# Feed-forward with its dense and routed stages in one block, and attention whose rotary pairs are exchanged by DMA

## The chip, the core and the metric

The kernel runs on one core of a Trainium2 chip. A core has five engines that work beside each other, each through its own list of instructions in order: TensorE (PE; weight loads are shown as PEld), VectorE (DVE), ScalarE (ACT), GpSimd (POOL) and SyncE (SP), which here only issues DMA transfers. They meet through semaphores: an instruction waits until a semaphore has reached a count. The metric is the device time of one execution in microseconds; the time before is 3757.59 us, the median of three runs (3749.31 to 3757.67).

## The reference

A macaron layer on x of 16 x 512 tokens with 256 channels: half a feed-forward, attention, half a feed-forward, each behind a layer norm and added to x.

```python
x = x + 0.5 * ffn(layernorm(x))
x = x + attn(layernorm(x))
x = x + 0.5 * ffn(layernorm(x))

def ffn(x):                       # T = 8192 tokens, H = 256, F = 768, 64 experts
    shared = swiglu(x, shared_w1, shared_w2)
    w, idx = top_k(softmax(x @ wg.T), 8);  w = w / sum(w)
    # the entries of each expert in token order; the first 160 count, the rest are dropped
    buf[e, rank] = x[token]                       # 64 x 160 x 256
    out = swiglu per expert (buf, expert_w1[e], expert_w2[e])
    return shared + scatter_add(out * w)

def attn(x):                      # 16 heads of 16, latent of 32
    q, k, v = split(x @ c_attn_w.T + c_attn_b)
    q_lat, k_lat, v_lat = q @ q2l.T + b, k @ kv2l.T + b, v @ kv2l.T + b
    q_lat = q_lat * cos + rotate_half(q_lat) * sin     # rotate_half: (-odd, even) of each pair
    k_lat = k_lat * cos + rotate_half(k_lat) * sin
    att = softmax(causal((q_lat @ wqk.T + b) @ k_lat.T * 32 ** -0.5))
    return ((att @ v_lat) @ l2o.T + b).reshape @ cproj.T + b
```

Everything is fp32. Where full precision is wanted and single passes are to be used, a value is split in a high and a low part (fp32r) and the product is made of three terms: high x high, high x low and low x high.

## The kernel before

Five stages run one after the other, each in a block of its own with a barrier of all engines at its end: `ffn_dense` d1, `ffn_routed` r1, `attention` at, `ffn_dense` d2, `ffn_routed` r2.

**Dense.** 16 blocks of 512 tokens. Each block is normalised, transposed, multiplied up (L328, three terms), gated (ScalarE's silu at L389, VectorE's product at L507), multiplied down in four tiles of 128 tokens (L341) and added to half of x. Beside that the gates are computed and, for each expert, how many of its entries came before each token. Three tables go to memory for the routed stage: `xtab` (normalised rows with their gate weights), `cumtab` (running counts per tile of 128 tokens and expert, issued by SyncE at L254) and `cend` (the counts at the end of each tile). `cend` is written when all blocks are done.

**Routed.** 64 experts in 16 groups of four, with 160 places each: 128 and a tail of 32; the four tails of a group fill one more tile. For a group g, VectorE finds from `cend` which tile of tokens each place falls in (`tiles_of`, L861 to L869), GpSimd gathers the rows of `cumtab` (L694), VectorE counts within the tile and has the token (`tokens_of`, L876), GpSimd gathers the rows of x (L704), TensorE transposes them (L740 and the tail's L747) and ScalarE copies them to `xT`. Then come, expert by expert, up (L762), down (L772) and the transposition back (L781, L782), and GpSimd adds the weighted rows to the result in memory. The weights of an expert (2304 KB) are loaded by SyncE into one of four slots, as soon as the expert that held the slot is done. The counts are loaded in two parts: those of the first eight experts and the tails ahead of everything (from L646 of the code), the rest (`cend_all`) behind the first group's weights.

**Attention.** 16 batches of four quarters (four heads each): 64 quarters. A quarter of the program has eleven slots, and in each slot TensorE has one bank of scores and what the tables put there: `MAX_AT` (products whose only use is the maximum of each row, for a later quarter), `LATENT_AT` (the latents of K and Q, and the product with Wqk), and `BATCH_AT` (what comes once a batch: transposes of x, v, transposes of y, the projection). These results go through a ring of `RING` = 5 banks in the order of the tables; a bank is filled again when its taker has read it. Two more banks hold scores, one the weighted sum.

The rotation needs, beside a latent, the same latent with the partners of each pair exchanged. Pairs lie on neighbouring partitions. Before, TensorE computes K's exchanged latent from exchanged weights (`latk_s`, six passes at L1272 as for `latk`), and for Q the exchange is put in the weights of the product: `qk` is two products, with `rot_qc` (L1275) and with `rot_qs` (L1276). VectorE makes `rot_kc`, `rot_qc` and `rot_qs` (L1565), ScalarE `rot_ks` (L1383). GpSimd multiplies `rot_ks` by the sines (`k_sin`, L1462) and adds (`k_add`, L1467). ScalarE rounds the high part of K (`k_hi`, L1403) and of Q (`q_hi`, L1397), GpSimd subtracts for K's low part (`k_lo`, L1472), VectorE for Q's (L1545). SyncE puts these parts in `stacks`, twelve transfers of 128 KB per quarter (`stack`, L1194), and two rows of maxima (`shift`, L1201). A quarter's latents are made three quarters ahead (`AHEAD`).

What sets the order: each engine walks all slots of all quarters in the tables' order, and waits for the counts of its operands. SyncE has in a quarter q the rows of maxima of q + 1 and then the twelve transfers of q + 3:

```python
                    if in_quarter(q + 1):
                        shift(q + 1)
                    if in_quarter(q + AHEAD):
                        stack(q + AHEAD)
```

## Time and profile before

| | us |
|---|---|
| median of 3 runs | 3757.59 |
| the profiled execution | 3754.21 |
| its span | 3752.1 |
| PE busy | 3510.4 (94%) |
| DVE busy | 1778.0 (47%) |
| POOL busy | 1262.0 (34%) |
| ACT busy | 1215.2 (32%) |

The profile is of one execution. Its span is 2.1 us under the time of that execution. The stages lie in it like this: dense to 519, routed to about 1251, attention to about 2486, dense to 3008, routed to the end. Busy shares are means over all of these; what an engine does in one stage is read from windows. PE's time in a row is modelled from its pipeline, so the time between the starts of two rows tells what one costs.

### The profile page before, as it was taken

The page shows a single profiled execution, that of the slowest core. Times are in us where ns is not written, and L with a number is a line of the kernel's source. Part 1 is how long each engine was busy: PE and PEld are TensorE (multiplying, and loading weights), DVE is VectorE, ACT ScalarE, POOL GpSimd, SP SyncE. Part 2 cuts the span into 40 slices and gives each one's busy share as a digit, 9 for nine tenths or more (in the row PEclk, how much of TensorE's full clock was granted, in tenths as well). Part 3 has the DMA queues.
Part 4 walks back from the last instruction along what each step waited for, and adds up shares of the span by engine and source line. Part 5 has one row for each costly group of instructions (what it writes and reads, how often), then busy time and mean ns, then how long its engine had stood idle before and what let it go on. Part 6 is the DMA issues. An engine that isn't in the chain of part 4 may idle for free. (4 is left out here: it accounts for less than half of the span.)

```text
span 3752.1 us, 59008 instructions
## 1 busy us (share of the span) xinstructions
PE 3510.4 (94%) x21600; PEld 2954.6 (79%) x21600; DVE 1778.0 (47%) x5946; ACT 1215.2 (32%) x2096; POOL 1262.0 (34%) x1331
## 2 busy tenths in 40 slices
PE   7999969999999689999999999969999959999998
PEld 6888859999999556666666666648888859999998
DVE  5555522332232266776777677645555423332232
ACT  3333311111111145555555554533333201111111
POOL 0000014555554334444444444410000035555553
PEclk9999979999999799999999999979999979999999
DMA  3222238788887244444444544432222167788884
GB/s 120 81 79 75 70 109 293 246 269 264 267 266 254 52 108 109 108 112 110 120 103 106 126 109 103 110 110 76 76 76 77 58 239 263 252 269 262 266 267 145
DMA packets 250702, 581.61 MB, mean 155 GB/s; under 512 B 51744, under 2 KB 174816, under 8 KB 233312
## 3 DMA queue, kind: packets, MB, share of 16 engines
q1 hardware_dynamic: 213088, 520.73, 43.2%
q0 software_dynamic: 37376, 57.71, 8.2%
q8 instruction: 149, 2.44, 0.3%
q14 instruction: 89, 0.73, 0.1%
HBM read 404.61 MB, written 71.99 MB: 127 GB/s over the span
## 5 line engine op out<-in xcount | busy, mean ns | idle before, releaser
L762 PE MATMUL r_up<-r_xT,r_w 128*128 128x160 f32 x6144 | 876.4, 301 | 7.8 <-DVE r_hT L920 6.6
L762 PEld LDWEIGHTS r_up<-r_xT,r_w 128*128 128x128 f32 x6144 | 852.6, 192 | 10.2 <-issue 9.1
L1553 DVE CUSTOM_DVE_ANT_0 at_ring<-at_ring,at_mask 128x512 f32<-128x512 f32 (+3 forms) x1024 | 484.5, 510 | 227.6 <-PE at_ring L1255 226.9
L920 DVE TENSOR_TENSOR r_hT<-r_up,r_silu 128x480 f32<-128x480 f32 x256 | 168.0, 657 | 872.3 <-ACT r_silu L827 872.3
L1411 ACT ACTIVATE at_prob<-at_score 128x512 f32<-128x512 f32 (+1 forms) x704 | 382.3, 557 | 235.3 <-PE at_score L1306 230.1
L772 PE MATMUL r_down<-r_hT,r_w 128*128 128x160 f32 x3072 | 440.6, 300 | 6.0 <-DVE r_hT L920 2.0
L772 PEld LDWEIGHTS r_down<-r_hT,r_w 128*128 128x128 f32 x3072 | 423.3, 190 | 12.8 <-issue 12.8
L827 ACT ACTIVATE r_silu<-r_up 128x480 f32<-128x480 f32 x256 | 146.0, 570 | 777.9 <-PE r_up L762 777.9
L686 POOL MEMSET r_unused<- 128x3 f32 x2 | 0.2, 105 | 1043.8 <-POOLq L224 1043.8
L341 PE MATMUL d_down<-d_w,d_hT 128*128 128x256 f32 x1536 | 339.9, 381 | 0.0
L1306 PE MATMUL at_score<-at_stacks 98*128 98x512 f32 (+3 forms) x1024 | 324.7, 369 | 13.6 <-ACT at_prob L1411 13.6
L341 PEld LDWEIGHTS d_down<-d_w,d_hT 128*128 128x128 f32 x1536 | 289.5, 190 | 42.4
L1255 PE MATMUL at_ring<-at_stacks 96*128 96x512 f32 (+3 forms) x1024 | 296.2, 352 | 20.4 <-DMA at_stacks<-at_parts 19.8
L328 PE MATMUL d_up<-d_xT_hi,d_w_hi 128*128 128x512 f32 x768 | 310.4, 404 | 4.3 <-DVE d_hT L507 2.6
L1255 PEld LDWEIGHTS at_ring<-at_stacks 96*128 96x128 f32 x1024 | 174.6, 192 | 177.3 <-DVE at_negmax L1553 79.0
L328 PE MATMUL d_up<-d_xT_hi,d_w_lo 128*128 128x512 f32 x768 | 301.0, 392 | 0.0
L328 PE MATMUL d_up<-d_xT_lo,d_w_hi 128*128 128x512 f32 x768 | 300.7, 392 | 0.0
L507 DVE TENSOR_TENSOR d_hT<-d_up,d_silu 128x512 f32<-128x512 f32 x192 | 132.2, 689 | 294.5 <-ACT d_silu L389 294.0
L1477 POOL TENSOR_SCALAR_AFFINE_SELECT at_prob<-at_prob 128x512 f32<-128x512 f32 x256 | 162.0, 636 | 300.7 <-ACT at_prob L1411 299.5
L684 POOL TENSOR_TENSOR r_unused<-r_unused 128x1 f32<-128x1 f32 x192 | 51.4, 268 | 561.6 <-issue 397.0
L1306 PEld LDWEIGHTS at_score<-at_stacks 98*128 98x128 f32 x1024 | 172.0, 190 | 58.3 <-ACT at_prob L1411 28.5
L389 ACT ACTIVATE d_silu<-d_up 128x512 f32<-128x512 f32 x192 | 114.8, 598 | 288.8 <-PE d_up L328 262.5
(199 smaller groups left out, 5464.9 us busy)
## 6 DMA issues: line engine op xcount, KB each, us to landing
r_w<-in_experts SPq DMA_DIRECT2D x128, 2304.0 KB, 10.0
at_stacks<-at_parts SPq DMA_DIRECT2D x768, 128.0 KB, 2.4
xtab<-d_xln SPq DMA_DIRECT2D x32, 512.0 KB, 3.4
d_xin<-in_x SPq DMA_DIRECT2D x16, 512.0 KB, 5.4
d_xres<-in_x SPq DMA_DIRECT2D x16, 512.0 KB, 4.6
x<-d_xout SPq DMA_DIRECT2D x16, 512.0 KB, 3.0
at_xin<-x SPq DMA_DIRECT2D x16, 512.0 KB, 5.1
at_xres<-x SPq DMA_DIRECT2D x16, 512.0 KB, 4.0
```

Of the source, the lines that this page charges most:

```text
L328: last = pe.matmul(dst[:], w[:, c, o:o + P], x[b.odd][:, c, :], start=(c == 0 and x is xT_hi and w is w1_hi), stop=(c == CC - 1 and w is w ...
L341: last = pe.matmul(down[q][:, (t % 2) * C:(t % 2 + 1) * C], hT[b.odd][:, f, t * P:(t + 1) * P], w2[:, f, :], start=(f == 0), stop=(f == FC ...
L507: dve.tensor_tensor(hT[b.odd][:, f, :], up1[f % 2][:], silu[f % 2][:], ALU.mult)\
L762: last = pe.matmul(dst[:, j * CAP:(j + 1) * CAP], w1[k][:, c, o:o + P], xT[:, c, k, :], start=(c == 0), stop=(c == CC - 1))
L772: last = pe.matmul(down[:, c * CAP:(c + 1) * CAP], w2[k][:, f, c * P:(c + 1) * P], hT[k % 2][:, f, :], start=(f == 0), stop=(f == FC - 1))
L827: act.activation(silu[s][:], up2[s][:, 0:HF * CAP], ACT.Silu).then_inc(silu_ready, 1)
L920: dve.tensor_tensor(hT[k % 2][:, s * HF:(s + 1) * HF, :], up1[s][:, 0:HF * CAP].rearrange("p (f n) -> p f n", f=HF), silu[s][:].rearrange( ...
L1255: last = pe.matmul(w[:, j * width:(j + 1) * width], stacks[k % HC][0:STACK, 1, h, t * P:(t + 1) * P], stacks[k % HC][0:STACK, 0, h, 0:widt ...
L1306: last = pe.matmul(score[n % 2][:, j * W[kt]:(j + 1) * W[kt]], st_[:, 0, h, kt * P:(kt + 1) * P], st_[:, 1, h, kt * P:BLK], start=True, st ...
L1411: act.activation(prob[kt][:, heads[0]:heads[0] + len(heads), :].rearrange("p h n -> p (h n)"), score[n % 2][:, 0:len(heads) * W[kt]], ACT. ...
L1477: pool.affine_select(prob[kt][:, :, 0:P], prob[kt][:, :, 0:P], [[0, 4], [1, P]], ALU.is_ge, 0.0, base=0, channel_multiplier=-1).then_inc(s ...
L1553: last = dve.tensor_tensor_reduce(w[:, j * width:(j + 1) * width], w[:, j * width:(j + 1) * width], mask[:, BLK - width:BLK], -1.0, 3.0e38 ...
```

## The change

**Feed-forward.** `ffn_dense` and `ffn_routed` become one function `ffn` in one block, with no barrier between. Of the routed part's start, this is now done while the last dense blocks run: SyncE writes `cend` and reads the first part of it back in the turn of block 14 (`keep_counts`); the first two experts' weights are loaded once block 14's downs are done, the third after the last up, the fourth after the last down (their memory is that of the dense stage's buffers); VectorE finds tiles and tokens of group 0 inside block 15; GpSimd gathers them; TensorE transposes group 0's rows between the two halves of the last downs. The load of the rest of `cend_all` follows the fourth weights.

**Attention.** `latk_s`, the second product of `qk`, `rot_qs` on VectorE and `sin_q` are gone. ScalarE copies the latents to `lat_k` and `lat_q`; SyncE exchanges the pairs with four transfers of 128 KB a quarter (`swap_pairs`), even partitions to odd and odd to even; GpSimd multiplies and adds for Q too (`q_sin`, `q_add`). The latents are made four quarters ahead instead of three, and `stack` is issued in halves, with the exchange of the following quarter between them. Of the banks, the ring has four and the scores three. Places in the tables move, `load_x`, statistics and scale of the norm one quarter earlier.

```diff
-def ffn_dense(nc, tag, src, acc, xtab, cumtab, cend_dram, a):
+def ffn(nc, tag, src, acc, xtab, cumtab, cend_dram, a):
...
+                def keep_counts():
+
+                    sp.dma_start(cend_dram, cend[:]).then_inc(cend_kept, 16)
+                    sp.wait_ge(cend_kept, 16)
+                    sp.dma_start(cend_all[:, 0:2 * GRP, :],
+                                 cend_dram[0:2 * GRP, :].unsqueeze(0).to_broadcast([P, 2 * GRP, NT])).then_inc(e_const_in, 16)
+                    for k in range(GRP):
+                        rows = cend_dram.rearrange("(g k) t -> k g t", k=GRP)[k].unsqueeze(0)
+                        sp.dma_start(cend_tail[TAIL * k:TAIL * (k + 1), :, :],
+                                     rows.to_broadcast([TAIL, NG, NT])).then_inc(e_const_in, 16)
...
+                    if more == 1:
+                        keep_counts()
...
+                sp.wait_ge(down_ready, 2 * (NBLK - 1))
+                sp.wait_ge(tables_kept[0], 48 * (NBLK // 2))
+                load_expert(0)
+                load_expert(1)
+                sp.wait_ge(up_ready, NBLK * FC)
+                load_expert(2)
                 keep_out(Blk(NBLK // 2 - 1, 1))
...
+                sp.wait_ge(down_ready, 2 * NBLK)
+                load_expert(3)
+                sp.dma_start(cend_all[:, 2 * GRP:E, :],
...
-                    downs(b)
+                    downs(b, 0)
+                    if not more:
+                        pe.wait_ge(cum_read, NBLK)
+                        turn_rows(0)
+                    downs(b, 1)
+                    if not more:
+                        turn_rows_tail(0)
...
+                    if not more:
+                        dve.wait_ge(e_const_in, 16 * e_N_CONST)
+                        tiles_of(0)
                     product(b, 0)
...
                     product(b, 3)
                     if more:
                         lo_xT(b.plus(1))
+                    if not more:
+                        tokens_of(0)
+                        x_indices(0)
+                        tiles_of(1)
                     product(b, 4)
...
-RING = 5
+RING = 4
+SCORE = 3
...
-LATENT_AT = {0: "latk_s", 1: "latk", 3: "latq", 6: "qk"}
...
+LATENT_AT = {6: ("latk", AHEAD + 1), 7: ("latq", AHEAD + 1), 4: ("qk", AHEAD)}
...
+                def swap_pairs(q):
+                    for ready, swapped, x, y in ((lat_k_ready, k_swapped, lat_k, rot_ks),
+                                                 (lat_q_ready, q_swapped, lat_q, rot_qs)):
+                        sp.wait_ge(ready, q + 1)
+                        need(sp, k_rotated if x is lat_k else q_rotated, q)
+                        for odd in range(2):
+                            sp.dma_start(y[odd:P:2, :], x[1 - odd:P:2, :]).then_inc(swapped, 16)
+
+                def stack(q, heads):
+                    if 0 in heads:
+                        sp.wait_ge(k_lo_ready, q + 1)
+                        wait_taken(sp, ("qk", q, 0))
+                        need(sp, score_ready, NB * (q - HC + 1))
+                    for h in heads:
...
-                        stack(q + AHEAD)
+                        stack(q + AHEAD, (0, 1))
+                    if in_quarter(q + AHEAD + 1):
+                        swap_pairs(q + AHEAD + 1)
+                    if in_quarter(q + AHEAD):
+                        stack(q + AHEAD, (2, 3))
...
-                        pe.matmul(w[:], qk_w[:, 0, :], rot_qc[:], start=True, stop=False)
-                        last = pe.matmul(w[:], qk_w[:, 1, :], rot_qs[:], start=False, stop=True)
+                        last = pe.matmul(w[:], qk_w[:], rot_q[:], start=True, stop=True)
...
+                def q_sin(q):
+                    pool.wait_ge(q_swapped, 32 * (q + 1))
+                    st.step(pool.tensor_tensor(rot_qs[:], rot_qs[:], sin[:], ALU.mult))
+
+                def q_add(q):
...
+                    pool.tensor_tensor(rot_q[:], rot_qc[:], rot_qs[:], ALU.add).then_inc(q_rotated, 1)
...
                         if s == 1:
+                            q_sin(q + AHEAD)
+                            q_add(q + AHEAD)
+                        elif s == 3:
                             k_sin(q + AHEAD)
-                        elif s == 2:
                             k_add(q + AHEAD)
```

TensorE's list at the hand-over from dense to routed in the first feed-forward, before: the last downs, the barrier's branches, the transposes of group 0 and the first up.

```order
L341 MATMUL d_down<-d_w,d_hT 128x256 x6
L341 MATMUL d_down<-d_w,d_hT 128x256 [waits d1_out_ready]
L341 MATMUL d_down<-d_w,d_hT 128x256 x11
L224 UNCONDITIONAL_BRANCH
L733 UNCONDITIONAL_BRANCH [waits barrier_Pool_Activation_PE_DVE_SP_release]
L740 MATMUL r_turn<-r_ident,r_x_rows 128x128 [waits r1_x_rows_in,r1_const_in]
L740 MATMUL r_turn<-r_ident,r_x_rows 128x128 x7
L747 MATMUL r_turn<-r_ident,r_x_rows 128x128 [waits r1_xT_ready]
L747 MATMUL r_turn<-r_ident,r_x_rows 128x128
L762 MATMUL r_up_0<-r_xT,r_w 128x160 [waits r1_xT_ready,r1_w_in0]
```

The same place after the change; `d_side` is the pair of banks that the transposes now use.

```order
L516 MATMUL d_down<-d_w,d_hT 128x256 x6
L526 MATMUL d_side<-d_ident,d_x_rows 128x128 [waits d1_x_rows_in,d1_cum_read]
L526 MATMUL d_side<-d_ident,d_x_rows 128x128 x7
L516 MATMUL d_down<-d_w,d_hT 128x256 [waits d1_out_ready]
L516 MATMUL d_down<-d_w,d_hT 128x256 x11
L533 MATMUL d_side<-d_ident,d_x_rows 128x128 [waits d1_e_xT_ready]
L533 MATMUL d_side<-d_ident,d_x_rows 128x128
L548 MATMUL d_up_0<-d_e_xT,d_held_w 128x160 [waits d1_e_xT_ready,d1_w_in0]
```

The barrier is gone, and the eight transposes stand between the halves of the last downs; so the gathered rows are wanted half the downs earlier than the dense work ends.

SyncE's list for one quarter of attention, before: the two rows of maxima and the twelve stack transfers.

```order
L1201 DMA at_stacks<-at_m_both 1x16x128 [waits at_dve_taken]
L1201 DMA at_stacks<-at_m_both 1x16x128
L1194 DMA at_stacks<-at_parts 32x2x512 [waits at_score_ready,at_dve_taken,at_k_lo_ready]
L1194 DMA at_stacks<-at_parts 32x2x512 x11
```

SyncE's list for one quarter after the change.

```order
L1221 DMA at_stacks<-at_m_both 1x16x128 [waits at_dve_taken]
L1221 DMA at_stacks<-at_m_both 1x16x128
L1214 DMA at_stacks<-at_parts 32x2x512 [waits at_score_ready,at_dve_taken,at_k_lo_ready]
L1214 DMA at_stacks<-at_parts 32x2x512 x5
L1204 DMA at_rot_ks<-at_lat_k 64x512 [waits at_k_rotated,at_lat_k_ready]
L1204 DMA at_rot_ks<-at_lat_k 64x512
L1204 DMA at_rot_qs<-at_lat_q 64x512 [waits at_q_rotated,at_lat_q_ready]
L1204 DMA at_rot_qs<-at_lat_q 64x512
L1214 DMA at_stacks<-at_parts 32x2x512 x6
```

The four exchanges belong to the next quarter and stand in the middle of this quarter's stack, behind its wait for the low part of K.

GpSimd's list for one quarter after the change; before, the two instructions on `at_rot_qs` and `at_rot_q` were not there, and the one on `at_rot_ks` waited for ScalarE.

```order
L1505 AFFINE_SELECT at_prob<-at_prob 128x512 [waits at_exp_ready]
L1488 TENSOR_TENSOR at_rot_qs<-at_rot_qs,at_sin 128x512 [waits at_q_swapped]
L1495 TENSOR_TENSOR at_rot_q<-at_rot_qc,at_rot_qs 128x512 [waits at_held,at_dve_taken,at_ring_ready]
L1479 TENSOR_TENSOR at_rot_ks<-at_rot_ks,at_sin 128x512 [waits at_k_swapped]
L1484 TENSOR_TENSOR at_rot_k<-at_rot_kc,at_rot_ks 128x512 [waits at_held,at_dve_taken]
L1505 AFFINE_SELECT at_prob<-at_prob 128x4x128 [waits at_exp_ready]
L1500 TENSOR_TENSOR at_parts<-at_rot_k,at_parts 128x512 [waits at_k_hi_ready]
```

So the low part of K, which is the last of these, comes behind both exchanges, though it needs only the first.

## Rows read from the trace of the kernel before

**Rows 1.** Windows: us, busy PE PEld DVE ACT POOL, clock, DMA share, GB/s.

```profile
1330.00:2470.00 1140.00, 1095.05 (x6581) 740.02 (x6580) 798.51 (x2818) 591.01 (x1083) 506.17 (x529) 1.00 0.45 109
582.00:584.00 2.00, 2.00 (x11) 2.00 (x10) 0.00 (x0) 0.00 (x0) 1.41 (x2) 0.60 0.84 341
```

**Rows 2.** Timeline, TensorE in attention: start, us, line, operation, count.

```profile
1705.58 0.40 PE L1272 MATMUL at_ring<-at_xT_hi,at_lk_hi 128*128 128x512 f32 x1
1705.81 0.39 PE L1272 MATMUL at_ring<-at_xT_lo,at_lk_hi 128*128 128x512 f32 x1
...
1712.32 0.27 PE L1259 MATMUL at_ring<-at_ident,at_negmax 128*16 128x128 f32 x1
...
1715.50 1.02 PE L1275 MATMUL at_ring<-at_rot_qc,at_qk_w 128*128 128x512 f32 x2
1716.36 1.02 PE L1276 MATMUL at_ring<-at_rot_qs,at_qk_w 128*128 128x512 f32 x2
...
1783.86 0.27 PE L1259 MATMUL at_ring<-at_ident,at_negmax 128*16 128x128 f32 x1
```

**Rows 3.** Timeline, TensorE at the first hand-over; in brackets the idle time before, and its releaser.

```profile
508.54 10.52 PE L341 MATMUL d_down<-d_w,d_hT 128*128 128x256 f32 x48
...
552.67 1.94 PE L740 MATMUL r_turn<-r_ident,r_x_rows 128*128 128x128 f32 x8 [33.61 <-DMA r_x_rows<-xtab,r_x_idx]
...
557.10 12.98 PE L762 MATMUL r_up<-r_xT,r_w 128*128 128x160 f32 x72 [0.63 <-ACT r_xT L818]
...
580.05 5.17 PE L762 MATMUL r_up<-r_xT,r_w 128*128 128x160 f32 x24 [3.01 <-DVE r_hT L920]
...
588.32 3.42 PE L762 MATMUL r_up<-r_xT,r_w 128*128 128x160 f32 x24
```

**Rows 4.** Timeline, TensorE at the second hand-over.

```profile
2999.64 8.58 PE L341 MATMUL d_down<-d_w,d_hT 128*128 128x256 f32 x39
...
3069.46 6.38 PE L762 MATMUL r_up<-r_xT,r_w 128*128 128x160 f32 x24 [3.54 <-DVE r_hT L920]
...
3078.94 3.42 PE L762 MATMUL r_up<-r_xT,r_w 128*128 128x160 f32 x24
```

**Rows 5.** Chain of waits, one piece later in the routed stage: start, us.

```profile
3098.71 9.78 PE r_up L762 x72
```

**Rows 6.** Timeline, the other engines around the first hand-over.

```profile
483.41 0.63 SPq L254 DMA_DIRECT2D cumtab<-d_cum  x1
...
503.93 0.69 DVE L507 TENSOR_TENSOR d_hT<-d_up,d_silu 128x512 f32<-128x512 f32 x1 [2.03 <-ACT d_silu L389]
...
526.79 0.99 SPq L659 DMA_DIRECT2D r_ident<-in_ident  x1
...
531.16 0.35 DVE L861 TENSOR_SCALAR r_ended<-r_cend_all,r_slot 128x256 f32<-128x256 f32 x1 [11.38 <-DMA r_ident<-in_ident]
...
541.39 0.83 DVE L876 TENSOR_TENSOR r_below<-r_cum_rows,r_slot 128x640 f32<-128x640 f32 x1 [8.99 <-DMA r_cum_rows<-cumtab,r_cum_idx]
...
578.10 0.35 DVE L861 TENSOR_SCALAR r_ended<-r_cend_all,r_slot 128x256 f32<-128x256 f32 x1 [7.95 <-DMA r_cend_all<-cend]
```

**Rows 7.** DMA issues of the page: count, KB each, median us to landing.

```profile
r_cend_tail<-cend SPq DMA_DIRECT2D x8, 128.0 KB, 4.2
```

**Rows 8.** SyncE's stack transfers: timeline, then issue (ns) and landing (us), minimum/median/maximum.

```profile
1738.01 7.71 SPq L1194 DMA_DIRECT2D at_stacks<-at_parts  x12
...
L1194 SPq DMA_DIRECT2D at_stacks<-at_parts x755: 585/598/2202, 1329.6 to 2443.8; - x189
...
DMA to landing us min/median/max: 1.8/2.4/4.8
```

**Rows 9.** Timeline, GpSimd's rotation of K in one quarter.

```profile
1745.12 1.28 POOL L1462 TENSOR_TENSOR at_rot_ks<-at_rot_ks,at_sin 128x512 f32<-128x512 f32 x1 [5.40 <-ACT at_rot_ks L1383]
1746.55 1.29 POOL L1467 TENSOR_TENSOR at_rot_k<-at_rot_kc,at_rot_ks 128x512 f32<-128x512 f32 x1
...
1749.03 1.29 POOL L1472 TENSOR_TENSOR at_parts<-at_rot_k,at_parts 128x512 fp32r<-128x512 f32 x1 [0.60 <-ACT at_parts L1403]
```

More of the change, by code:

```diff
@@ new lines, in _, with group @@
+                pool.wait_ge(pad_kept, 16 * 3)
+                for b in range(2):
+                    pool.wait_ge(tables_kept[b], 48 * (NBLK // 2))
+                gather_cum(0)
+                gather_x(0)
+                gather_cum(1)
+                def group(g, more):
+                    if more >= 1:
+                        gather_x(g + 1)
+                    if more >= 2:
+                        gather_cum(g + 2)
+                    for k in range(GRP):
+                        add_y(g, k)
@@ new lines, in expert_downs @@
+                def expert_downs(g, k):
+                    x = g * GRP + k
+                    need(pe, yT_ready, x)
+                    pe.wait_ge(e_h_ready, 2 * x + 2)
+                    for c in range(CC):
+                        for f in range(FC):
+                            last = pe.matmul(e_down[:, c * CAP:(c + 1) * CAP], e_w2[k][:, f, c * P:(c + 1) * P],
+                                             e_hT[k % 2][:, f, :], start=(f == 0), stop=(f == FC - 1))
+                    last.then_inc(e_down_ready, 1)
@@ L346, in _, with backs @@
+                def backs(g, k):
+                    x = g * GRP + k
+                    pe.wait_ge(yT_ready, x + 1)
+                    need(pe, y_ready, x)
+                    for c in range(CC):
+                        pe.transpose(back[:, c * P:(c + 1) * P], yT[:, c, 0:P], ident[:])
+                        last = pe.transpose(back[0:TAIL, C + c * P:C + (c + 1) * P], yT[:, c, P:CAP], ident[:])
+                    last.then_inc(back_ready, 1)
                 pe.wait_ge(first_in, 16 * N_FIRST)
@@ L939, in _, with group @@
                 tokens_of(1)
-                def turn(g, more):
-                    product(g, 0, 0)
-                    product(g, 0, 1)
+                def group(g, more):
+                    expert_product(g, 0, 0)
+                    expert_product(g, 0, 1)
                     y_indices(g)
@@ L1069, in attention @@
         xT_lo = sb("xT_lo", [P, CC, BLK], FR)
+        lat_k = sb("lat_k", [P, BLK])
+        lat_q = sb("lat_q", [P, BLK])
         rot_ks = sb("rot_ks", [P, BLK])
@@ L1112, in attention @@
         ring = [bank(f"ring{b}") for b in range(RING)]
-        score = [bank(f"score{b}") for b in range(2)]
+        score = [bank(f"score{b}") for b in range(SCORE)]
         obank = bank("obank")
```

842 lines of the change are left out of this document (392 added, 450 removed).

## The prediction

> **What bounds the kernel now.** I read the windows first, then the lines of the timeline at the two places where dense work hands over to routed work, and then one quarter of attention engine by engine.
>
> In attention the window shows TensorE busy 1095 of 1140 us at a granted clock of 1.00, VectorE 799, ScalarE 591, GpSimd 506 [rows 1]. So there TensorE sets the pace, and the reader is to see how little room lies under it: about 4%. Four quarters take 1783.86 - 1712.32 = 71.54 us from one transpose of the maxima to the same one a batch later [rows 2], 17.88 per quarter; there are 64 quarters.
>
> Between dense and routed TensorE does next to nothing. In layer 1 the last dense down ends at 508.54 + 10.52 = 519.06, the transposes begin at 552.67 after a wait of 33.61 for gathered rows, and the first expert product begins at 557.10 [rows 3]. It also runs slowly (12.98 us for 72 passes, where a later 72 take 9.78 [rows 3, 5]), and the third product waits 3.01 and then takes 5.17 for 24 passes, where 24 take 3.42 further on [rows 3]. The wait's name is VectorE's product, but VectorE itself had stood 7.95 us for `cend_all` [rows 6]. Layer 2 has the same shape (3.54 and 6.38) [rows 4].
>
> **Fusing dense and routed.** From the end of the dense downs to the product at 588.32 are 69.26 us in layer 1, and to the one at 3078.94 in layer 2, where the downs end at 2999.64 + 8.58, 70.72 us [rows 3, 4]. The work in that stretch is 168 passes, at 9.78 / 72 = 0.136 us each 22.8, and some 1.5 us of transposes: 24.4. Lost now: 44.9 and 46.3 us.
>
> What of it stays is worked out in layer 1 on the times of before. SyncE writes `cend` right behind the tables of block 15, whose first issue is at 483.41 [rows 6]; with a trip to memory of 2.4 (the stacks' landing, [rows 8], for want of a nearer row) and the 4.2 that the rows of `cend_tail` take to land [rows 7], and the issues between, the counts are in by about 493. `tiles_of` and the gather of counts take 541.39 - 531.16 = 10.2, so rows are there at about 503. VectorE reaches `tokens_of` after the fourth product, which ends at 504.6 [rows 6]; from there to the rows of x landed is 552.67 - 541.39 = 11.3 [rows 3, 6], which gives 515.9. TensorE comes to the transposes after half of the last downs, 508.54 + 5.26 = 513.8. It waits 2.1, does the other half of the downs, and waits another 1.1 for the tail's copies: 3.2 us a layer. The rest of `cend_all` has fewer weight loads ahead of it and is asked for two experts later, so I put its wait at nothing; if it stays it costs back the 3.0 to 3.5. The weight loads now start while dense work runs; their cover is the last block's products. Gain: 44.9 + 46.3 - 6.4 = **84.8**. From below: if loads and gathers hinder each other so that half the loss stays, 42. From above: nothing stays, 91.
>
> **Attention, what goes.** Each quarter loses the swapped latent, 6 passes spaced 0.23 us, and one of the two Wqk products, whose two passes are spaced 0.86 [rows 2]: 1.4 + 0.86 = 2.26 us on TensorE. VectorE loses one operation (`rot_qs`), ScalarE gains one (`lat_k`, `lat_q` for `rot_ks`). These two have 30 to 48% of the window free [rows 1], so I price them at nothing; were VectorE late, TensorE would wait at the next bank. If TensorE stayed the bound, a quarter would be 17.88 - 2.26 = 15.6.
>
> **Attention, what comes.** A loop over one quarter closes that was open before, because SyncE must first issue half the stack of quarter q (after the low part of K is there) and only then exchanges the pairs of quarter q + 1, from which the next low part is made. Its steps, from the end of the low part of K:
> SyncE issues six stack transfers at 7.71 / 12 = 0.64 [rows 8]: 3.9. Then four exchanges at 0.60, the middle of the stack's issues [rows 8]; the last one is issued at 5.7 and lands 2.4 later (same 128 KB, on-chip to on-chip [rows 8]), at 8.2. GpSimd then does the new sine product and sum of q, 1.43 + 1.29 like those of k [rows 9], to 10.9, and the old ones of k, ScalarE's high part and the low part again, 1749.03 + 1.29 - 1745.12 = 5.2 [rows 9]: 16.2. The sequence of q_hi and q_lo beside it is one copy and one subtraction of the same size and ends at about the same time; SyncE waits for that too. In the two quarters of a batch with proj and v on TensorE the latent comes about 0.4 late, 0.2 on the mean. So **16.4 a quarter**, between the two ends that follow.
>
> The exchange is not in the trace, so it is bounded. At 0.585 an issue and a landing of 1.8, the lowest of the stacks [rows 8], the loop is 15.1, and TensorE's 15.6 is then what counts. At 0.99 an issue, the dearest row of SyncE I use [rows 6], and 4.8, the longest landing [rows 8], the last is issued at 6.9 and lands at 11.7: 19.8. I take 0.60 and 2.4, since the stack row is the nearest in size, direction and queue. No end below 15.6 is possible, as TensorE's own passes remain.
> The new maxima slots, one score bank more and one ring bank less, and the latents moved one quarter earlier only shift what waits: I count them nothing within this loop. What could break that: with one ring bank less, the third maxima of a quarter wait until VectorE has taken the Wqk product; that wait lies inside the same 16.4 as long as the low part of q is no later than that of K.
>
> Setup loses a few products and splits, 2.6 us, which I leave out against the longer run-in of the earlier latents.
>
> A price at which the clock counts: behind waits of 3.01 and 3.54 the granted clock was 0.60 [rows 1] and 24 passes took 1.75 to 2.96 us longer [rows 3, 4], while attention as a whole runs at 1.00 [rows 1]. The Trainium skill, "TensorE: Matmul & The Clock Gate", section "Part 1: The HAM clock gate", says that the engine's clock follows how busy it has lately been and that a loop which waits for a transfer in every turn can fall back to the lower one each time. The row of 0.60 agrees; attention so far shows none of it. In a loop of 16.4 with 15.6 of work the wait is 0.8 a quarter, well under those 3 us, so it has no place in the sum; it is a rival below.
>
> **Sum.** The profiled execution took 3754.2 (span 3752.1), 3.4 under the median 3757.6. 64 x (17.88 - 16.4) = 95. 3754.2 - 84.8 - 95 = 3575, and I predict this for the median too.
>
> **Rivals.**
> A, the loop stays hidden: landings near 1.8, or SyncE ahead of its waits, and TensorE bounds at 15.6. For it: the waits on transfers in attention are few so far. Against it: every step of the loop is a row, and they sum to more than 15.6. Time: 3754.2 - 84.8 - 64 x 2.26 = 3525.
> B, part of it falls away: either half the loss at the hand-over stays (3575 + 42 = 3617), because the weight loads, 2304 KB each, run beside the gathers; or the loop is dearer by a microsecond (17.4: 3639); or the clock falls in each quarter, and the loop with 2.4 us more, the middle of what the slow passes cost, is 18.8: attention then loses 64 x 0.9 = 58 instead of gaining, 3728. For the last speaks the row of 0.60, against it the 1.00.
> C, slower: the exchanges sit at the top of their bounds, because 64 partitions in steps of two are dearer to issue and land than four stacks. Loop 19.8 + 0.2 = 20.0, attention 64 x 2.1 = 136 longer, 3754 - 85 + 136 = 3805. Slower begins where the loop eats the 84.8: at 17.88 + 84.8 / 64 = 19.2, and clearly so (0.3%, about 11 us, is what a measurement of this kernel can tell from no change) at 19.4, that is with the exchange 3 us above my sum. Against it: the median of 755 issues is 0.60, and only single ones are dear.
> D, the change doesn't do what it says: the gathers come too late for the last block, and attention's loop is what it was. Both at once would be no change; the order of instructions speaks against the first, since the gathers' transposes stand between the two halves of the last downs.
>
> **How the numbers follow.** Forecast (3530 to 3620) 0.58; A 0.14; B 0.19, of which the clock's 0.06; no change (loop at about 19.2) 0.03; C 0.06. The range leaves out C and the clock of B, 0.12 together. Its low end is A with the whole 91 at the hand-over and the setup's 2.6, 3516, less the 8 us that the runs of before lie apart (3749 to 3758), rounded to 3505; its high end takes a dearer loop of 18.0 (3677): 3505 to 3680. Faster 0.91, same 0.03, slower 0.06.
>
> **What will show it.** At the hand-over: TensorE idle 2 to 4 us ahead of the transposes, no wait on `cend_all`, the first 72 passes at about 9.8. In attention: quarters of 16.4, GpSimd waiting on the transfer into `rot_qs`, SyncE on the low part of K, TensorE's share of busy time below 96%, the clock at 1.00, the exchange at 0.6 and 2.4. Wrong would make it: a quarter of 15.6 with no such waits (A), an exchange landing over 4 (C), a clock below 0.9 in attention (B).

## The result, and the profile after

The changed kernel takes 3665.77 us (median of 4 runs, 3659.52 to 3671.63) against 3756.59 before (also of 4, one more than the table of before has): a ratio of 0.9761, 95% interval 0.9745 to 0.9778. It is faster, by 91 us where 183 were forecast, and the time lies inside the range of the prediction (3505 to 3680), near its upper end.

Where the time came from is read at TensorE's landmarks in the two traces (spans 3752.1 and 3657.7):

| stretch | before | after | difference | forecast |
|---|---|---|---|---|
| start to the end of the first routed stage | 1251.1 | 1215.0 | -36.1 | -41.7 |
| from there to attention's first transposes of x | 46.5 | 43.0 | -3.5 | left out (-2.6) |
| from there to the first transpose of maxima | 37.1 | 51.2 | +14.1 | left out |
| 63 quarters, between transposes of maxima | 1123.4 | 1098.0 | -25.4 | -93 |
| last one to the second feed-forward's first transposes | 41.9 | 34.9 | -7.0 | 0 |
| second feed-forward | 1241.7 | 1205.1 | -36.6 | -43.1 |

So the hand-overs gave 73 of 85, the loop 25 of 93 (63 of its 64 quarters), and the longer run-in (14.1) took back more than the setup and the shorter tail gave (10.5).

TensorE's transposes of the maxima in the changed kernel, one per quarter (durations in ns, then first and last start):

```profile
L1283 PE MATMUL at_ring<-at_ident,at_negmax x64: 271/272/421, 1309.1 to 2407.1; 128*16 128x128 f32 x64
```

(2407.1 - 1309.1) / 63 = 17.43 a quarter, where the same division gives 17.83 before ([rows 2], one batch, gave 17.88) and the forecast was 16.4. The same division is used for every kernel below. The traces of e6 and e7, whose attention is that of the changed kernel, give 17.51 and 17.63, so a difference of 0.2 between two traces decides nothing by itself.

The window of attention answers the first of [rows 1] (us, busy PE, PEld, DVE, ACT, POOL, clock, DMA share, GB/s):

```profile
1330.00:2400.00 1070.00, 972.88 (x5899) 657.04 (x5892) 748.49 (x2670) 595.61 (x1107) 635.41 (x633) 0.94 0.55 142
```

And these are TensorE's waits in 1000 us of it, from 1330 to 2330 (who waited, for whom, us in all, times, longest):

```profile
PE at_ring L1279 <- DMA at_stacks<-at_parts: 50.3, 32, 3.5
PE at_score L1326 <- ACT at_prob L1431: 18.1, 14, 2.8
PE at_ring L1279 <- DVE at_parts L1575: 11.3, 44, 0.6
PE at_ring L1279 <- DVE at_negmax L1595: 11.0, 13, 1.6
```

TensorE is busy 91% instead of 96% and the granted clock is 0.94 instead of 1.00. The longest of its waits is one that the prediction did not name: the first product of maxima waits for the stack.

The first hand-over, TensorE's timeline, then SyncE's and VectorE's, answers [rows 3, 6]:

```profile
514.80 6.72 PE L516 MATMUL d_down<-d_w,d_hT 128*128 128x256 f32 x16 [4.91 <-DVE d_hT L803]
521.52 1.06 PE L526 MATMUL d_side<-d_ident,d_x_rows 128*128 128x128 f32 x8
...
528.61 10.02 PE L548 MATMUL d_up<-d_e_xT,d_held_w 128*128 128x160 f32 x72 [0.63 <-ACT d_e_xT L675]
...
552.19 3.42 PE L548 MATMUL d_up<-d_e_xT,d_held_w 128*128 128x160 f32 x24
...
493.06 15.46 SPq L378 DMA_DIRECT2D d_held_w<-in_experts  x3
...
510.57 0.82 DVE L836 TENSOR_TENSOR d_below<-d_cum_rows,d_slot 128x640 f32<-128x640 f32 x1 [6.49 <-DMA d_cum_rows<-cumtab,d_cum_idx]
514.05 1.29 DVE L803 TENSOR_TENSOR d_hT<-d_up,d_silu 128x512 f32<-128x512 f32 x2
```

The barrier's gap is gone, and the product that began at 588.32 begins at 552.19. But the gathered counts land at 510.5, not at 503; VectorE stands in front of them with the last two products behind it (514.05), so it is the downs that wait (4.91) and not the transposes, and 16 passes of the downs then take 6.72 us, where 24 take 5.34 later on: from 514 to 520 the granted clock is 0.51, near the lower of its two levels (1.2 GHz), and from 520 to 540 it is 0.98.

### The profile page after: what moved, and what is told of

It is laid out like the page before. It is cut to its first block and busy times, and to the rows that moved or that the text cites. A ratio compares the mean times of both kernels' runs of the same rounds, so it can differ in the third digit from the quotient of the medians.

```text
span 3657.7 us, 58614 instructions
## 1 busy us (share of the span) xinstructions
PE 3410.6 (93%) x21064; PEld 2881.5 (79%) x21064; DVE 1749.3 (48%) x5879; ACT 1241.3 (34%) x2158; POOL 1416.3 (39%) x1459
## 5 line engine op out<-in xcount | busy, mean ns | idle before, releaser
L548 PE MATMUL d_up<-d_e_xT,d_held_w 128*128 128x160 f32 x6144 | 866.4, 299 | 1.3 <-ACT d_e_xT L675 1.3
L548 PEld LDWEIGHTS d_up<-d_e_xT,d_held_w 128*128 128x128 f32 x6144 | 842.6, 190 | 3.3 <-issue 2.2
L412 POOL TENSOR_TENSOR d_e_unused<-d_e_unused 128x1 f32<-128x1 f32 x192 | 51.0, 266 | 1533.0 <-DVE d_cum_idx L829 986.0
L880 DVE TENSOR_TENSOR d_e_hT<-d_up,d_e_silu 128x480 f32<-128x480 f32 x256 | 168.3, 657 | 864.8 <-ACT d_e_silu L684 864.8
L558 PE MATMUL d_down<-d_e_hT,d_held_w 128*128 128x160 f32 x3072 | 440.6, 300 | 6.1 <-DVE d_e_hT L880 2.0
L558 PEld LDWEIGHTS d_down<-d_e_hT,d_held_w 128*128 128x128 f32 x3072 | 423.3, 190 | 12.8 <-issue 12.8
L1279 PE MATMUL at_ring<-at_stacks 96*128 96x512 f32 (+3 forms) x1024 | 324.9, 372 | 98.5 <-DMA at_stacks<-at_parts 73.9
L684 ACT ACTIVATE d_e_silu<-d_up 128x480 f32<-128x480 f32 x256 | 146.0, 570 | 761.4 <-PE d_up L548 761.4
L1279 PEld LDWEIGHTS at_ring<-at_stacks 96*128 96x128 f32 x1024 | 192.5, 206 | 261.8 <-DMA at_stacks<-at_parts 87.6
L516 PEld LDWEIGHTS d_down<-d_w,d_hT 128*128 128x128 f32 x1536 | 292.2, 192 | 54.1 <-DVE d_hT L803 10.4
L1326 PE MATMUL at_score<-at_stacks 98*128 98x512 f32 (+3 forms) x1024 | 312.2, 357 | 18.5 <-ACT at_prob L1431 18.1
L1337 PE MATMUL at_obank<-at_prob,at_v 128*32 128x512 f32 (+3 forms) x2048 | 195.3, 454 | 1.0 <-POOL at_prob L1505 0.8
```

The costliest lines, as they stand in the source:

```text
L516: last = pe.matmul(down[q][:, (t % 2) * C:(t % 2 + 1) * C], hT[b.odd][:, f, t * P:(t + 1) * P], w2[:, f, :], start=(f == 0), stop=(f == FC ...
L548: last = pe.matmul(dst[:, j * CAP:(j + 1) * CAP], e_w1[k][:, c, o:o + P], e_xT[:, c, k, :], start=(c == 0), stop=(c == CC - 1))
L558: last = pe.matmul(e_down[:, c * CAP:(c + 1) * CAP], e_w2[k][:, f, c * P:(c + 1) * P], e_hT[k % 2][:, f, :], start=(f == 0), stop=(f == FC ...
L684: act.activation(e_silu[s][:], up2[s][:, 0:HF * CAP], ACT.Silu).then_inc(e_silu_ready, 1)
L880: dve.tensor_tensor(e_hT[k % 2][:, s * HF:(s + 1) * HF, :], up1[s][:, 0:HF * CAP].rearrange("p (f n) -> p f n", f=HF), e_silu[s][:].rearra ...
L1279: last = pe.matmul(w[:, j * width:(j + 1) * width], stacks[k % HC][0:STACK, 1, h, t * P:(t + 1) * P], stacks[k % HC][0:STACK, 0, h, 0:widt ...
```

## The experiments

**Is it the sum of its two parts?** The fused feed-forward with attention as before.

```diff
-    ffn_dense(nc, "d1", ...); ffn_routed(nc, "r1", ...)
+    ffn(nc, "d1", ...)          # and d2 likewise; attention() untouched
```

> The fused feed-forward with the attention of before. From the trace of the changed kernel I read that the two hand-overs give 36 us each and attention only some 22. Theory (the parts add up): 3757 - 73 = 3684. Rival (part of the 36 is lost again in attention, or attention's small gain is owed to the feed-forward): 3665 to 3675. Rival (the prediction's 84.8 for the hand-overs): 3672.

3681.13 us, ratio 0.9805 (0.9789 to 0.9822). The feed-forward's part is 74 to 75, where the landmarks had 73; of the 91 this leaves 15 for attention by the medians, 22 by the landmarks (the traced execution, 3659.52, was the shortest of its four). Quarters took 17.88, as before (17.83). So neither rival: no loss is handed from one part to the other that can be told from the spread.

**Which wait makes the quarter 17.4?** Three edits of the changed kernel.

```diff
 def vector_slot(q, s):            # e2: Q's low part ahead of the maximum
-    return now[:1] + late + now[1:]
+    first = [x for x in late if x[0] == "qk"]
+    return first + now[:1] + [x for x in late if x not in first] + now[1:]
...
 def ring_slot(q, s):              # e3: Wqk product ahead of the first maxima
-        out.append((LATENT_AT[s][0], ...))
+        out.insert(0 if s == 4 else len(out), (LATENT_AT[s][0], ...))
...
                 def k_sin(q):     # e4: no exchange; q_sin likewise
-                    pool.wait_ge(k_swapped, 32 * (q + 1))
-                    st.step(pool.tensor_tensor(rot_ks[:], rot_ks[:], sin[:], ALU.mult))
+                    pool.wait_ge(lat_k_ready, q + 1)
+                    need(pool, k_rotated, q)
+                    st.step(pool.tensor_tensor(rot_ks[:], lat_k[:], sin[:], ALU.mult))
...
-                    if in_quarter(q + AHEAD + 1):
-                        swap_pairs(q + AHEAD + 1)
```

> VectorE takes the Wqk product (Q's low part) ahead of the maximum of its slot, nothing else is changed. Theory A (Q's low part ends 1.1 us after K's, because it stands behind a maximum on VectorE, and SyncE's stack waits for it): the lag falls to 0.3 to 0.5, quarters of 16.8 in place of 17.5, so 3666 - 64 x 0.7 = 3621. Theory B (the stacks' landing holds up the first maxima on TensorE, and the Wqk product behind them): the product comes no earlier, 0.2 to 0.3 a quarter, 3650. Theory C (TensorE's own work and its clock set 17.5): 3666.

> TensorE does the Wqk product ahead of the first maxima of its slot, which wait for the stacks; VectorE's order follows the ring as before. Theory A (VectorE's order): the product begins some 1 us earlier, but Q's low part still stands behind the second maxima: 0.3 a quarter, 3647. Theory B (stacks' landing ahead of the product): quarters of 16.5 to 16.8, 3615. Theory C (TensorE's own work and clock): 3666.

> The exchange is left out: SyncE issues no exchange, and GpSimd multiplies the latents themselves by the sines, so the rotation lacks its partner values. All other work stays. Theory of the loop (SyncE's issues and the landing of the exchange lie on the path of every quarter, 1.9 and 2.5 us): the loop opens, TensorE is the bound at 15.6 to 16, attention 64 x 1.6 = 100 us shorter, 3565. Theory C (TensorE's own work, its clock and the bank that Q's low part frees late set 17.5): 3640 or more.

e2: 3643.55 (0.9708, 0.9692 to 0.9724), quarters of 17.18: 22 us by the medians, half of what theory A gave. The lag of Q's low part fell from 1.12 to 0.21 us on the mean, as it said, but TensorE's wait for the stacks stayed (52.7 in the 1000 us where the changed kernel has 50.3). And the stack did not follow the low parts at once, because SyncE's list has the two rows of maxima ahead of it. One quarter of e2, GpSimd, SyncE and VectorE:

```profile
1911.97 1.28 POOL L1501 TENSOR_TENSOR at_parts<-at_rot_k,at_parts 128x512 fp32r<-128x512 f32 x1 [0.22 <-ACT at_parts L1424]
...
1912.39 1.20 SPq L1222 DMA_DIRECT2D at_stacks<-at_m_both  x2
1912.50 0.75 DVE L1576 SCALAR_TENSOR_TENSOR at_parts<-at_ring,at_cols,at_parts 128x512 fp32r<-128x512 f32 x1
...
1913.70 3.87 SPq L1215 DMA_DIRECT2D at_stacks<-at_parts  x6
```

Both low parts are done at 1913.25, the rows of maxima are issued by 1913.59, and only then comes the stack. So it is in 44 of the 49 quarters in the middle, and the stack starts 0.52 after both low parts on the mean; in the changed kernel it is so in 7 of 49, and the stack starts 0.12 after them.

e3: 3814.45 (1.0156), quarters of 19.94, which none of the three theories had. TensorE's waits in it, 1070 us of attention:

```profile
PE at_ring L1306 <- DVE at_parts L1575: 119.7, 52, 2.8
PE at_score L1326 <- ACT at_prob L1431: 17.7, 14, 2.4
PE at_ring L1279 <- DVE at_negmax L1595: 15.9, 14, 1.3
PE at_ring L1279 <- DMA at_stacks<-at_parts: 6.5, 9, 1.3
```

With the product one place earlier in the ring, the transposes of the output (L1306) are the fourth fill behind it and need its bank, which VectorE frees only after the second maxima. The stacks are no longer waited for (6.5), but a new wait of 120 us is there. The edit moved two things at once and decides nothing on theory B.

e4, which leaves out the exchange and so computes a rotation without its partner values: 3587.16 (0.9551, 0.9535 to 0.9567), quarters of 16.44. The exchange lies on the path of the quarter, as the theory of the loop said, though 80 us came of it and not 100.

**Banks, transfers of the feed-forward, another issuer.**

```diff
-RING = 4                                # e5
-SCORE = 3
+RING = 5
+SCORE = 2
...
                 load_expert(0)          # e6 (e7: the wait ahead of load_expert(0))
+                sp.wait_ge(cum_in, 16 * CH)
                 load_expert(1)
...
                         act.activation(lat_k[:], ...).then_inc(lat_k_ready, 1)
+                        swap(k, lat_k_ready, k_rotated, k_swapped, lat_k, rot_ks)   # e8; lat_q likewise
```

> Five ring banks and two score banks, as before the change; all else as changed. Theory: the bank that Q's low part holds is no longer waited for at the third maxima (12 us of TensorE's waits in the window, 0.2 a quarter), but scores wait more for ScalarE (18 us now): 3650 to 3680, so the split of the banks is not what made attention miss its 16.4. Rival (the ring bank closes a loop from Q's low part over TensorE's 13 us of work back to the Wqk product): 3620 or less.

> In the feed-forward the second expert's weights are loaded when the gathered counts are in; only the first load lies beside that gather. Theory (the gather of counts took 16.7 us in place of 9 to 10 because two weight loads run beside it, VectorE stood in front of it with two products in its hand, TensorE waited 4.9 in the downs and fell to the lower clock): counts some 3 to 6 us earlier, two hand-overs of up to 5.5 us each, 3655 to 3661. Rival (the later weights make the second expert wait): 3666 to 3680.

> Both first loads wait until the gathered counts are in. Theory (as for the run with one): the gather takes 9 to 10 us, counts at 503, no wait in the downs of the last block, 5.5 us a hand-over, if the first weights, asked for at 503, land before 521: 3655. Rival: the gather of x now runs beside both loads and is late instead, or the first weights are: 3666 or more.

> The same four exchanges, issued by ScalarE right behind the copies of the latents instead of by SyncE in the middle of the stack. Theory of the loop (SyncE's row of sixteen issues lies on it twice, ahead of the exchange and ahead of the stack's end): the exchange lands 1.0 us earlier and the stack 2.2 us earlier, quarters of 16.4 to 16.6, 3666 - 64 x 1.0 = 3602. Rival (ScalarE's 2.2 us of issues a quarter hold up its exponentials and K's high part): 3650 to 3700. Rival (TensorE's own work and clock): 3666.

e5: 3683.21 (0.9806, 0.979 to 0.9823), quarters of 17.84. So a third score bank in place of a fifth ring bank is worth 17 us by the medians, 26 by the quarters of the two traces, and I had priced it at nothing: with two, TensorE's wait for ScalarE's exponentials is 61.9 us in 1070 instead of 18.1. The 11.8 us that the changed kernel waits for Q's low part to free a ring bank are gone in it, without a gain; what a fifth ring bank would give beside a third score bank was not run.

e6 and e7: 3670.18 (0.9779, 0.9763 to 0.9796) and 3672.73 (0.9778, 0.9762 to 0.9795), both like the changed kernel. In e6 the counts came when the prediction had them, and the wait went one step on; VectorE, then TensorE:

```profile
503.50 0.83 DVE L837 TENSOR_TENSOR d_below<-d_cum_rows,d_slot 128x640 f32<-128x640 f32 x1 [0.20 <-DMA d_cum_rows<-cumtab,d_cum_idx]
...
520.10 1.94 PE L527 MATMUL d_side<-d_ident,d_x_rows 128*128 128x128 f32 x8 [7.54 <-DMA d_x_rows<-xtab,d_x_idx]
...
552.56 3.42 PE L549 MATMUL d_up<-d_e_xT,d_held_w 128*128 128x160 f32 x24
```

The counts were read at 503.5, but the rows of x, beside the second and third weights now, came only at 520, and the landmark of 552.19 is at 552.56. In e7 the counts came without a wait and the rows of x at 523.46, after a wait of 10.44. The theory's cause was right and its gain was not.

e8: 3664.16 (0.9759, 0.9743 to 0.9775), quarters of 17.72: no gain. Its waits of TensorE, 1070 us of attention:

```profile
PE at_score L1316 <- ACT at_prob L1429: 49.0, 74, 1.3
PE at_ring L1269 <- DVE at_parts L1573: 20.1, 51, 0.4
PE at_obank L1327 <- POOL at_prob L1503: 17.8, 33, 0.8
PE at_ring L1269 <- DMA at_stacks<-at_parts: 11.8, 16, 1.8
```

The wait for the stacks fell from 55.2 (in the same window of the changed kernel) to 11.8, as the theory of the loop said, and the rival's wait for exponentials rose by 31. The exchange itself landed later as well, after 2.9 us for K and 4.1 for Q at the median (2.2 and 2.1 in the changed kernel). Which of the two gave the gain back is not shown.

**The halves of a stack apart.** This is what e3 was to show, without moving the ring: TensorE's first wait asks for the six transfers of heads 0 and 1, which SyncE issues ahead of the exchange, and the other six are asked for three maxima later.

```diff
-MAX_BANKS = [(3, (0,)), (0, (0, 1, 2, 3)), (3, (1,)), (1, (0, 1)), (3, (2,)),
+MAX_BANKS = [(3, (0,)), (3, (1,)), (1, (0, 1)), (0, (0, 1, 2, 3)), (3, (2,)),
...
                     if kind == "max" and n == 0:
-                        pe.wait_ge(stack_in[k % HC], 16 * 12 * (k // HC + 1))
+                        pe.wait_ge(half_in[k % 2], 16 * 6 * (k // 2 + 1))
+                    if kind == "max" and n == 3:
+                        pe.wait_ge(stack_in[k % 2], 16 * 6 * (k // 2 + 1))
...
                 load_expert(0)          # e11
+                sp.wait_ge(x_rows_in, 16 * CH)
                 load_expert(1)
```

> TensorE waits for the two halves of a stack apart: the first three maxima of a quarter use heads 0 and 1 alone (the list of maxima is put in that order, its widths kept), the fourth waits for the rest. VectorE's order as changed. Theory B (the landing of the stack's last transfers, issued behind the exchange, holds up the first maxima and behind them the Wqk product): TensorE's waits on stacks fall from 55 us in the window to under 10, the Wqk product begins 0.5 to 1 us earlier, quarters of 16.7, 3666 - 45 = 3620. Theory A (Q's low part behind a maximum on VectorE) alone: 3650 to 3666, as the lag remains.

> The halves apart and Q's low part ahead of the maximum on VectorE, both together. If the two delays stand in one row (stack, first maxima, Wqk product, Q's low part, stack), their gains add: 22 + 45, 3600, quarters of 16.4. If another path of about the same length (the exchange, GpSimd's five operations, K's high and low part) is right behind, the sum is less: 3610 to 3625.

> As the last one, and in the feed-forward the second weights are loaded when the gathered rows of x are in, so only the first load runs beside a gather. Theory (weight loads and gathers hinder each other): counts at 503.5 as when the second load waited for the counts, rows of x at 515 instead of 520, TensorE's wait there 3 us instead of 7.5 and less of it at the lower clock, 4 to 5 us a hand-over: 8 to 10 us under the last one. Rival: the later weights of experts 1 and 2 cost the same: no difference.

> As the one with halves and Q's low part, and K's exchange issued by ScalarE, Q's by SyncE. SyncE's row is two issues (1.2 us) shorter, ScalarE's longer by 1.1. Theory of the loop: 0.5 to 0.8 a quarter less, 35 to 50 us under that one. Rival (ScalarE's order: exponentials late, as with all four exchanges on it, where TensorE's wait on them rose from 18 to 49 us): no gain, or 10 to 20 us slower.

e9: 3607.07 (0.9599, 0.958 to 0.9617), quarters of 16.63: 59 us by a wait that is asked for in two parts, with the maxima put in an order that suits it. Its row of quarters:

```profile
L1286 PE MATMUL at_ring<-at_ident,at_negmax x64: 271/272/421, 1305.1 to 2353.0; 128*16 128x128 f32 x64
```

And its waits of TensorE in the same 1000 us as above:

```profile
PE at_score L1329 <- ACT at_prob L1435: 18.6, 14, 3.3
PE at_obank L1340 <- POOL at_prob L1509: 17.8, 24, 1.0
PE at_ring L1282 <- DVE at_parts L1579: 11.5, 25, 0.7
PE at_ring L1299 <- POOL at_rot_q L1499: 11.5, 10, 1.9
PE at_ring L1282 <- DVE at_negmax L1599: 7.1, 13, 1.2
```

The 50.3 us for the stacks are gone from the list, and the Wqk product (L1299) now waits for GpSimd's sum of Q, the step that the prediction had in front of it. VectorE's order is as in the changed kernel, and still the lag of Q's low part is 0.21: theory B. What the new order of the maxima would do without the split wait was not run.

e10: 3602.40 (0.959, 0.9574 to 0.9606), quarters of 16.65, not to be told from e9. The two edits sit on one row and their gains do not add; the 16.4 of the expectation missed by 0.25. Its 3600 was met by luck: it was the sum of 22 and 45, and e9 alone gives 59.

e12: 3596.94 (0.9567, 0.9549 to 0.9585), quarters of 16.67. The loop did not get shorter by SyncE's two issues less; the 5 us under e10 are within the two intervals. The theory of the loop, which gave 35 to 50, misses here; K's exchange lands after 3.0 us at the median when ScalarE issues it, and after 2.2 in e10.

e11: 3613.85 (0.9617, 0.9601 to 0.9633), 11 slower than e10 instead of 8 to 10 faster. TensorE's and VectorE's rows at the first hand-over:

```profile
515.42 1.06 PE L527 MATMUL d_side<-d_ident,d_x_rows 128*128 128x128 f32 x8 [2.37 <-DMA d_x_rows<-xtab,d_x_idx]
...
544.73 0.35 DVE L822 TENSOR_SCALAR d_ended<-d_cend_all,d_slot 128x256 f32<-128x256 f32 x1 [12.10 <-DMA d_cend_all<-cend]
...
546.68 5.78 PE L549 MATMUL d_up<-d_e_xT,d_held_w 128*128 128x160 f32 x24 [6.05 <-DVE d_e_hT L881]
```

Here the prediction's own times hold: rows of x at 515.4 (515.9 on paper) and a wait of 2.37 (2.1). But the rest of the counts, behind the later weights, lands after 21 us, VectorE waits 12.10 for it, TensorE 6.05, and 24 passes take 5.78 instead of 3.42. It is the old wait of [rows 6], back again.

**What is left.** Two questions: whether the hand-over's missing 5.6 us are a matter of order or of bytes, and whether the row that I reckoned is what bounds the loop at 16.65.

```diff
                 # e13: in keep_counts, behind the tails, on e11
+                    sp.dma_start(cend_all[:, 2 * GRP:E, :], ...).then_inc(cend_in, 16)
...
                         if s == 1:      # e14, on e10: K ahead of Q on GpSimd
-                            q_sin(q + AHEAD)
-                            q_add(q + AHEAD)
+                            k_sin(q + AHEAD)
+                            k_add(q + AHEAD)
                         elif s == 3:    # and Q here
```

> As the run with halves, Q's low part first and the later weights, and the rest of the counts (1792 KB) is loaded in block 14's turn, right behind the tails, in place of behind the fourth weights. Theory (in the run before it the counts' landing, 21 us, gave back by a wait of 6 us what the gathers had gained): the wait goes, rows of x still at 515: some 10 us a hand-over under that run's 3614 and 5 under the one with halves and Q's low part alone: 3592. Rival (the bytes only move: weights of expert 2 or 3 are late now, and the first counts too): 3602 to 3614.

> As the run with halves and Q's low part first, and GpSimd does K's sine product and sum ahead of Q's, as the exchanges land. Theory (after the halves, the row of the prediction is what is left: first half of the stack, exchange, GpSimd's five operations, 16.3 in sum): K's low part comes some 1.5 to 2 earlier, Q's at the same time as K's was; quarters of 15.9 to 16.2, 3565 to 3580. Rival (TensorE's work with its clock is the bound at 16.7): 3600.

> Both of the two edits before it in one kernel. If they are independent: their gains add, 3565 to 3580.

e13: 3601.11 (0.9592, 0.9576 to 0.9608): 13 under e11, but like e10. TensorE in it at the first hand-over:

```profile
510.12 3.89 PE L517 MATMUL d_down<-d_w,d_hT 128*128 128x256 f32 x16 [1.33 <-DVE d_hT L804]
516.88 1.06 PE L527 MATMUL d_side<-d_ident,d_x_rows 128*128 128x128 f32 x8 [2.87 <-DMA d_x_rows<-xtab,d_x_idx]
...
531.99 3.50 PE L549 MATMUL d_up<-d_e_xT,d_held_w 128*128 128x160 f32 x24 [1.26 <-DVE d_e_hT L881]
...
548.81 3.42 PE L549 MATMUL d_up<-d_e_xT,d_held_w 128*128 128x160 f32 x24
```

The big waits are replaced by three small ones, and the landmark is at 548.81 instead of 552.19: 3.4 us of the 5.6 back in this layer, of which the time shows nothing that can be told from the run without it.

e14: 3617.12 (0.9643, 0.9623 to 0.9663), quarters of 16.85: slower, and both theories miss. TensorE's largest wait is now the other one:

```profile
PE at_ring L1300 <- POOL at_rot_q L1500: 35.2, 16, 3.6
PE at_score L1330 <- ACT at_prob L1436: 18.3, 14, 3.0
```

Q's sum comes later, and the Wqk product waits 35.2 for it instead of 13.1 in e10: Q's row is as long as K's. The rows of maxima come later too: in all of the 49 quarters they are issued behind both low parts, and the stack starts 0.56 after these (0.22 in e10). e15: 3615.21 (0.9628, 0.9612 to 0.9644), like e14.

## Why the prediction was wrong

**The loop of a quarter: the step that failed** is the sentence that Q's high and low part "ends at about the same time" as K's. The other terms held to within 0.3. Read quarter by quarter out of the changed kernel's trace (mean of the 49 in the middle, forecast in brackets): GpSimd's five operations with ScalarE's high part 7.85 (2.72 + 5.2), six stack transfers 4.14 (3.9), the exchange from K's first issue to Q's last 1.88 (1.8), its landing 2.52 (2.4), SyncE's step 0.12. That is 16.5. The forecast's terms add up to 16.0 where the sum has 16.2, a slip of 0.2 in the addition, so the loop as reasoned was 16.2 and not 16.4. The term not there is Q's low part: it ends 1.12 us after K's on the mean, SyncE's stack waits for both, and 16.51 + 1.12 = 17.63 is the measured mean of these quarters. (The terms follow one another without a gap and so must add up to it; what they show is which of them is off.) Rival B had a loop of 17.4 as a bare size, a microsecond dearer and without a cause; that 17.43 came is no merit of its reasoning.

One such quarter, GpSimd, VectorE and SyncE:

```profile
1922.01 1.28 POOL L1500 TENSOR_TENSOR at_parts<-at_rot_k,at_parts 128x512 fp32r<-128x512 f32 x1 [0.26 <-ACT at_parts L1423]
...
1923.21 0.75 DVE L1575 SCALAR_TENSOR_TENSOR at_parts<-at_ring,at_cols,at_parts 128x512 fp32r<-128x512 f32 x1
...
1924.02 3.88 SPq L1214 DMA_DIRECT2D at_stacks<-at_parts  x6
1928.00 1.19 SPq L1204 DMA_DIRECT2D at_rot_ks<-at_lat_k  x2
1929.28 1.18 SPq L1204 DMA_DIRECT2D at_rot_qs<-at_lat_q  x2
1930.50 4.49 SPq L1214 DMA_DIRECT2D at_stacks<-at_parts  x6
...
1933.36 1.29 POOL L1488 TENSOR_TENSOR at_rot_qs<-at_rot_qs,at_sin 128x512 f32<-128x512 f32 x1 [2.58 <-DMA at_rot_qs<-at_lat_q]
...
1936.89 0.50 PE L1279 MATMUL at_ring<-at_stacks 96*128 96x512 f32 x1 [0.59 <-DMA at_stacks<-at_parts]
1937.23 1.02 PE L1296 MATMUL at_ring<-at_rot_q,at_qk_w 128*128 128x512 f32 x2
```

K's low part is done at 1923.29, Q's at 1923.96, and the stack starts at 1924.02. The last two rows show why: GpSimd's sum of Q was there at 1936.09, but the Wqk product stands behind the first maxima on TensorE, and these wait for the whole stack, whose second half SyncE issues behind the exchange. So a second loop runs over the same SyncE row (stack, landing, maxima, Wqk product, Q's parts, stack), and I had looked at what the stack waits for, not at who waits for its end. The lag alone is not the whole of it: in e2 it is 0.21 as well, but the wait for the stacks stays, the rows of maxima hold the next stack, and the quarter is 17.18. e9 splits this wait and reorders the maxima for it: the lag is 0.21, the rows of maxima come last in 6 of 49 quarters, and the quarter is 16.63, 0.2 from the 16.4.

**What TensorE loses and the bound of 15.6.** Not reached by any run; 16.44 without the exchange. What holds the last microsecond is open: K's row (16.5 by its terms), Q's row (e14), SyncE's rows of maxima ahead of the stack and TensorE's work at a clock of 0.96 all lie close together, and no run parts them.

**The exchange's price** was well bounded: medians of 0.54 to 0.55 to issue and of 2.1 to 2.2 to land in the changed kernel, where 0.60 and 2.4 were taken. Rival C (4.8) did not come.

**Edits counted at nothing.** Wrong for the banks: the third score bank in place of a ring bank is worth 17 to 26 us (e5). Without it, attention would have gained nothing, since then the quarter is 17.84 and the time that of e1. Wrong for the run-in: 14 us longer. Without the exchange (e4) it is 43.0 instead of 51.2, so 8 of the 14 are the exchange's; where the rest comes from is not shown.

**The hand-over.** The gap, TensorE's wait on the rest of the counts and the slow first products went as reckoned (10.02 for 72 passes). The step that missed by 5.6 us in the first layer and 6.5 in the second is "the weight loads now start while dense work runs; their cover is the last block's products": the cover was TensorE's, but the loads ran beside the gather of counts. It took from 493.85 to 510.5, 16.7 in place of the 9 to 10 of [rows 6]; with one load beside it (e6) it took 10.4 and with none (e7) at most 9. The rows of x took 14.1 beside two loads (e6), 17.3 beside three (e7) and 8.5 beside none (e11). Rival B had this, with half of the loss staying where a fifth of it did. e6, e7, e11 and e13 show that the waits move with the order of the transfers. The Trainium skill, "DMA: Bandwidth & Descriptors", section "Issuing engines are not separate DMA queues", says that transfers of the different engines end up on the same 16 DMA engines and interleave. The trace agrees: from 493 to 511, with GpSimd's gather and two of SyncE's loads under way, the DMA engines are busy for 0.97 of the time on the mean.

**The clock** fell to 0.94 in attention, where the forecast was 1.00: TensorE idles 1.6 us a quarter. With the waits on stacks gone it is 0.96 to 0.97 (e9 to e13). No run held the clock alone, so what of the 0.2 to 0.3 that remain over 16.4 in these is its doing stays open.

**The better version.** e9, e10, e12 and e13 (3597 to 3607) beat both kernels by 59 to 69 us and 150 to 160; among them the runs do not decide.

## What to carry to other kernels

When a transfer is put into the middle of a queue, ask of everything behind it who waits for its last piece, and what stands behind that waiter on its engine; here a wait for twelve transfers at the head of a slot held up a product that needed none of them. A wait for a whole group can be asked for in the parts in which it is used: with the order of use changed to suit, that was worth 59 us here. And a prefetch moved under other work is hidden from the engine but not from the other transfers: order the small gathers that decide ahead of the bulk, and expect their waits to move rather than go.

## What the runs showed that was not expected

An exchange of neighbouring partitions, 64 rows of 2 KB in steps of two, is issued and lands like a plain transfer of the same 128 KB: 2.1 to 2.2 us against 2.4 for the stacks. A broadcast of 1792 KB to 128 partitions behind three weight loads landed after 21.2 us (e11), and after 14.1 in the changed kernel, behind one. With four issues of ScalarE a quarter, some 2.1 us, TensorE waited 31 us more for exponentials in 1070, although ScalarE was busy only 56% of that time before these were added; and the same exchanges landed after 2.9 and 4.1 us when ScalarE issued them.
